# A long-sequence attention and MLP kernel on eight cores: a weight load split in two, two key transposes moved, filler matmuls added

**Profile.** How to read it: one execution, slowest core, us unless ns; L and a number is a source line. 1 busy time by engine, 2 the same in 40 slices (tenths; PEclk the granted TensorE clock), 3 DMA queues, 4 the chain that set the end, 5 groups by cost and what they waited for, 6 DMA issues and landing times.

```text
span 390.2 us, 6148 instructions; the slowest of 8 cores (384.9 to 390.2 us)
## 1 busy us (share of the span) xinstructions
PE 354.8 (91%) x2264; PEld 160.3 (41%) x2264; DVE 234.4 (60%) x534; ACT 279.5 (72%) x331; POOL 23.4 (6%) x48
## 2 busy tenths in 40 slices
PE   2679988999999999999899999699958999999993
PEld 1344332223332322333223333123214888888883
DVE  4687388655696554574493281138739776756445
ACT  2539789899999999999899999759964442212130
POOL 2001000101000001000000030030050000000000
PEclk9988999999999999999999999969997999999998
DMA  6602936849559878355927569669049200000001
GB/s 179 176 24 94 182 104 149 206 136 203 131 118 166 197 154 185 122 122 125 155 72 134 106 120 276 134 160 331 8 116 363 74 3 0 0 2 0 2 4 57
DMA packets 35406, 47.72 MB, mean 122 GB/s; under 512 B 10079, under 2 KB 25774, under 8 KB 35370
## 3 DMA queue, kind: packets, MB, share of 16 engines
q1 hardware_dynamic: 29610, 27.92, 35.4%
q0 software_dynamic: 5088, 18.75, 15.7%
q10 hardware_dynamic: 672, 0.59, 0.5%
HBM read 30.91 MB, written 14.45 MB: 116 GB/s over the span
## 4 chain that ended last, share of the span: by engine, by line
PE 72%; DVE 11%; DMA 7%; ACT 4%; issue 4%; SPq 0%; ACTq 0%; DVEq 0%
PE PS L744 27%; PE PS L736 19%; PE PS L973 15%; PE PS L956 4%; ACT PB L788 3%; DMA KSD<-khl 2%; PE PS L518 2%; DMA qTb<-qb 2%; PE PS L509 2%; DMA KSL<-KSD 2%; DMA xo<-in_xo 1%; PE PS L565 1%; DVE TP L390 1%; ACT xq L1470 1%; PE PS L982 1%
## 5 line engine op out<-in xcount | busy, mean ns | idle before, releaser
L788 ACT ACTIVATE PB<-PS 128x1024 f32<-128x1024 f32 x256 | 238.6, 1067 | 14.6 <-PE PS L736 13.9
L744 PE MATMUL PS<-PB,values 128*17 128x512 f32 x1024 | 136.5, 605 | 0.9 <-ACT PB L788 0.9
L736 PE MATMUL PS<-QSL,KSL 49*128 49x512 f32 x512 | 100.3, 462 | 8.6 <-DMA KSL<-KSD 4.5
L736 PEld LDWEIGHTS PS<-QSL,KSL 49*128 49x128 f32 x512 | 42.5, 188 | 124.8 <-ACT PB L788 114.7
L1034 ACT ACTIVATE hf_r<-PS,s 128x512 f32<-128x512 f32 x16 | 10.8, 690 | 45.8 <-PE PS L973 45.8
L744 PEld LDWEIGHTS PS<-PB,values 128*17 128x17 f32 x1024 | 17.1, 95 | 39.2 <-issue 36.2
L973 PE MATMUL PS<-hidden_b_r,h_r 128*128 128x512 f32 x128 | 29.3, 390 | 0.0
L973 PE MATMUL PS<-hidden_a_r,h_r 128*128 128x512 f32 x128 | 29.2, 389 | 0.0
L617 DVE CAST khl<-PS 128x512 fp32r<-128x512 f32 x15 | 10.4, 691 | 31.0 <-PE PS L518 25.7
L608 DVE SCALAR_TENSOR_TENSOR xq<-PS,mx,alpha 128x256 f32<-128x256 f32 x32 | 13.9, 479 | 21.7 <-PE PS L509 21.5
L973 PEld LDWEIGHTS PS<-hidden_a_r,h_r 128*128 128x128 f32 x128 | 24.0, 188 | 5.0
(11 more groups left out here) (163 smaller groups left out, 302.6 us busy)
## 6 DMA issues: line engine op xcount, KB each, us to landing
h_r<-in_mlp POOLq DMA_DIRECT2D x16, 512.0 KB, 11.2
KSD<-khl SPq DMA_DIRECT2D x30, 256.0 KB
KSL<-KSD SPq DMA_DIRECT2D x30, 256.0 KB, 5.4
VSD<-values POOLq DMA_DIRECT2D x8, 544.0 KB, 4.3
KSL<-KSD SPq DMA_DIRECT2D x30, 128.0 KB, 5.8
w_r<-in_mlp POOLq DMA_DIRECT2D x6, 512.0 KB, 7.2
xg<-in_x POOLq DMA_DIRECT2D x5, 512.0 KB, 6.6
xg<-in_x SPq DMA_DIRECT2D x3, 512.0 KB, 4.2
```

What stands on the lines that cost most here:

```text
L736: ins = pe.matmul(PS[:, 2 * slot + e, :], KSL[r, key_slot, kt % 16 * P:(kt % 16 + 1) * P], QSL[r, g, :], start=True, stop=True, tile_posit ...
L744: ins = pe.matmul(ACC[i * 32:i * 32 + VW, :], V17[:, TQ * g + 2 * e + odd, unit, :], probs[odd][:, e * QW:(e + 1) * QW], start=unit == 0, ...
L788: act.activation(PB[:, pair % RING, :], PS[:, slot:slot + 2, :].rearrange("p a b -> p (a b)"), ACT.Exp).then_inc(probs_ready, 1)
```

**Timings so far.**

| what | before |
|---|---|
| median time | 392.44 us |
| profiled execution, its own time | 392.5 us |
| its span, slowest core (5) | 390.2 us |
| spans of cores 0 to 7 | 388.4, 386.4, 384.9, 389.2, 384.9, 390.2, 389.0, 385.5 us |
| PE busy | 354.8 us (91%) |
| ACT busy | 279.5 us (72%) |
| DVE busy | 234.4 us (60%) |
| ACT exponential, line 788 | 238.6 us, 256 of 1,067 ns, 14.6 us idle before them |
| PE scores, line 736 | 100.3 us; of the idle before them, 4.5 us on the DMA KSL<-KSD |

**Computes.**

```python
# x: 1 x 4096 x 256, 16 heads of 16, rank 32
proj = quant4(x) @ ternary_weight(Wqkv_w).T + Wqkv_b
q = proj.reshape(B, N, h, dk).transpose(0, 2, 1, 3)
k = v = proj.reshape(B, h, N, dk)
q, k = rotary(q, N), rotary(k, N)
ql, kl = q @ U, k @ U
y = softmax(einsum('bhnr,bhmr->bhnm', ql, kl) / sqrt(dk)) @ v
x = layernorm(x + quant4(y as B x N x d) @ ternary_weight(Wo_w).T)
# MLP, ternary weights, hidden width 1024
t = silu(tlin(x, w1, s1)) * tlin(x, w2, s2)
t = gelu(tlin(t, h1, ...)); t = gelu(tlin(t, h2, ...))
out = layernorm(x + tlin(t, w3, s3))
```

**Change tried.** In the table, the two transposes of the last tokens' keys, (KT_, 0, 7) and (KT_, 1, 7), go from units 102 and 106 to units 100 and 105; the fold (FO, 0, 5) goes from 100 to 102. The five 512 KB pieces of the first weight lot were issued together, behind the last store of values. Now three of them (w pieces 0 and 1, h piece 3) are issued once the last tokens' input buffer is used and the first key half of group 6 has landed; the values' store follows, and the last two pieces (h 0 and 1) behind it, under the old conditions. The filler matmuls before the first direct tile go from 4 to 11, and 7 new ones stand before the transposes of the second set of tokens, (XT, 0, 0).

```diff
--- before.py
+++ after.py
@@ -72,7 +72,7 @@
             48: (PR, 1, 4), 52: (KT_, 0, 4), 56: (FO, 0, 2), 61: (KT_, 1, 4), 64: (PR, 0, 5), 65: (PR, 1, 5),
             69: (KT_, 0, 5), 72: (KT_, 1, 5), 76: (WS, 0, 0), 78: (FO, 0, 3), 79: (PR, 0, 6), 80: (PR, 1, 6),
             83: (KT_, 0, 6), 87: (WT, 0, 0), 89: (FO, 0, 4), 91: (KT_, 1, 6), 94: (PR, 0, 7), 96: (PR, 1, 7),
-            100: (FO, 0, 5), 102: (KT_, 0, 7), 106: (KT_, 1, 7), 116: (FO, 0, 6)}
+            100: (KT_, 0, 7), 102: (FO, 0, 5), 105: (KT_, 1, 7), 116: (FO, 0, 6)}
 VECTOR_AT = {0: [(QUANTISED, 1, 0)], 5: [(ROTATE, 1, 0)], 8: [(ROTATE, 1, 1)], 9: [(QUERIES, 0, 0)], 12: [(QUANTISE, 2, 0)],
              17: [(ROTATE, 2, 0)], 20: [(QUANTISE, 3, 0)], 28: [(ROTATE, 2, 1)], 32: [(ROTATE, 3, 0)],
              35: [(QUERIES, 0, 1)], 36: [(ROTATE, 3, 1)], 38: [(QUANTISE, 4, 0)], 48: [(ROTATE, 4, 0)],
@@ -86,7 +86,7 @@
 assert len(USE) == len(ORDER)
 
 BANK = [BANKS_BEFORE[_k] if _k < len(BEFORE) else 7 for _k in range(len(ORDER))]
-WARMED = {(PR, 0, OWN): 2, (PR, 0, 0): 3, (Q0, 0, OWN): 2, (KD, 0, 0): 4}
+WARMED = {(PR, 0, OWN): 2, (PR, 0, 0): 3, (Q0, 0, OWN): 2, (KD, 0, 0): 11, (XT, 0, 0): 7}
 BANK_BEFORE = [max([_j for _j in range(_k) if BANK[_j] == BANK[_k]], default=-1) for _k in range(len(ORDER))]
 
 
@@ -888,12 +888,15 @@
         def load_first_layers(pool):
 
 
+            pool.wait_ge(x_used, TURN[G - 1] + 1)
+            pool.wait_ge(setup_full, USE[QG, 1, OWN] + 1)
+            pool.wait_ge(k_in[(G - 2) % 2][0], 64 * ((G - 2) // 2))
+            load_pieces(pool, 0, (0, 1), first_lot_in)
+            load_pieces(pool, 1, (3,), first_lot_in)
             store_values(pool, G - 1)
-            pool.wait_ge(x_used, TURN[G - 1] + 1)
             pool.wait_ge(setup_full, USE[PR, 1, G - 1] + 1)
             pool.wait_ge(k_in[(G - 2) % 2][1], 64 * ((G - 2) // 2 + 1))
-            load_pieces(pool, 0, FIRST_LOT[0], first_lot_in)
-            load_pieces(pool, 1, FIRST_LOT[1], first_lot_in)
+            load_pieces(pool, 1, (0, 1), first_lot_in)
 
             for i in range(2):
                 pool.wait_ge(k_out[i], 32 * G)
```

**Forecast.** Through the attention ScalarE's exponentials were the limit, closely followed by TensorE. Core 6 ends at 384.6 us; with 2.3 us between span and time 386.9 us, less 0.5 us for the fillers 386.4 us, range 383.7 to 390.0 us.

**After the run.** New time over old: 0.988, so faster.

The changed kernel takes 388.06 us (median of 4 runs, 387.46 to 389.05) against 392.16 us before, 4.1 us or 1.0% less by the medians: the ratio is 0.988, 95% interval 0.9848 to 0.9912, so 1.2% faster, within the 2% band. The profiled execution took 387.5 us, 5.0 us less than that of before.

The account below looks back on a forecast made before the run.

Parts of the forecast that it names:

- the 2% band: Whole kernel: a time within 2% of before, chance 0.81; faster by over 2% had 0.17, slower 0.02.
- The place and the currency: Start of group 7: scores wait for keys, TensorE idles 4.48 us on core 5; closing this gives ScalarE's idle time.
- The step that failed: Before group 7: store some 3.9 us sooner, plus one microsecond of the 17.3 from fewer weights beside it, ends the wait.
- the earlier transpose: Before group 7 on core 5: the transpose takes the fold's old place, so the keys' store goes out 3.9 us sooner.
- the lighter traffic beside the store: At group 7's key store: 1.5 of 2.5 MB of weights no longer run beside it; one microsecond needed, several expected.
- The term that was too large: ScalarE idle time around group 7 removed: core 5 from 390.2 to 384.0 us, core 6 from 389.0 to 384.6 us.
- strongest case for the other side: Early pieces move the wait to an earlier unit; fillers overrun holes by about 1.5 us each: 394 us, no separate chance.
- The start: First direct tile and scores: seven more fillers (1.8 us) fit a 1.95 us hole, may keep the clock up; 0.5 us.

Follow-up runs that it names:

- whole lot late: The kernel before, with the whole first weight lot (2.5 MB) issued only once the first half of group 7's keys has landed: 398.31 us, ratio 1.0136.

**Why the prediction was right, and where a step was not.**

**The main cause.** The kernel got 1.2% faster because dividing the weight lot took 1.5 of 2.5 MB from beside the memory trip of the keys of the last attention group, so that they arrive when the scores want them. With the lot's division alone the kernel takes 0.9933 of the time before (0.9903 to 0.9963); with the transposes moved alone 0.9991, with the fillers alone 0.9994. Both of the latter intervals contain 1. ScalarE's idle time after 200 us, on average of the cores, says the same more sharply: 4.1 us before, 0.45 us with the lot's division alone, 3.8 us with the transposes alone, 4.4 us with the fillers alone, 0.6 us with the whole change.

**The place and the currency held.** The prediction took the wait at the head of group 7 as the one hole that the change acts on, and ScalarE's idle time as what it is worth. ScalarE's idle time after 200 us fell from 4.1 to 0.6 us on average, from 6.15 to 0.87 us on core 5, whose span fell by 5.1 us. The MLP starts 4.2 us earlier on average. The part behind it is unchanged: 87.7 us on core 5 before, 87.9 us after.

**The step that failed: what each part is worth.** The prediction counted the earlier transpose as a full 3.9 us towards closing the wait, and the lighter traffic beside the store as needing only 1 us more, though it expected several. The runs turn that round. Moved alone, the transposes brought the store 3.6 us forward and lengthened the time from its issue to the load's from 9.1 to 12.9 us; the load was issued at 245.75 instead of 245.61 us, and nothing was gained. With the lot divided alone that time was 6.0 us, the load was issued at 242.4 us, and of ScalarE's idle time 0.45 us was left. With both it is issued at 239.6 us: the earlier store does arrive earlier once 1.5 MB are out of its way, but little idle time was left for it to remove. The forecast held in spite of this step because its sum asked only whether the wait closes, and not what closes it.

**Why an earlier store was no earlier.** With no weights beside it, the same 512 KB store takes 5.4 us from its issue to the load's, and its first packets move 1.0 to 1.5 us after the issue on every core. In the kernel before, some microseconds behind the 2.5 MB, it takes 9.1 us and the first packets come after 3.0 to 5.5 us; right behind them, with the transposes moved alone, 12.9 us and 4.5 to 6.0 us. On core 6 with the transposes moved alone the store is issued at 231.99 us, but SyncE's queue moves one packet before 237 us, while the weights' queue moves 1.63 MB in 230 to 237 us. In 237 to 242 us both queues move, 0.27 MB of the store and 1.34 MB of weights. In the kernel before the store of that core is issued at 237.80 us, and its first packets come in 242 to 243 us. The Trainium skill, page "DMA: Bandwidth & Descriptors", section "Queues, rings and completion order", says that each DMA engine goes round between the queues that have work for it and drains a whole packet from one before it switches. These traces agree in that both queues move from 237 us on, though the store's part was a sixth of the bytes. What holds the first packets back for that long is not shown by any run.

**The term that was too large.** The prediction took all of ScalarE's idle time off each core, so that they draw level at 384.6 us at most, and expected 386.4 us in all; the gain was 4.1 us against 6.0. Core 5 ended at 385.1 and core 3 at 385.0 us, and in the other three executions of the changed kernel the slowest core took 385.0, 386.1 and 386.6 us. On core 5 the trip was not shortened (17.3 us from store to first score in both kernels): the two late pieces were issued at 235.2 us, beside it, and the load took 11.2 us to the first score instead of 7.6. There 0.56 us of wait stayed, which cost ScalarE nothing, and a wait of 1.24 us for the keys of group 7's second half came new; the 0.87 us that ScalarE still idles are behind that one. And the early pieces slowed the store of group 6's second half from 5.4 to 10.2 us on average, which on core 3 opened a new hole: 1.57 us on TensorE, 3.05 us on ScalarE with the low clock behind it (0.60 in 238 to 241 us). The prediction's strongest case for the other side had two halves. One was the wait moving to an earlier unit: it came, on one core in this execution, at 1.57 us where the same core had waited 3.87 us for group 7's keys before. The other, fillers that overrun their holes, did not come.

**The start.** The prediction counted 0.5 us for the fillers. They fit in their hole, and the exponentials start 0.6 us sooner on average, but 0.3 us of it is left at 76 us, and the time with the fillers alone is 0.9994 of before. On core 5 the low clock only moved, from 27-33 us to 33-37 us, behind a new wait of TensorE for ScalarE; on average of the cores the granted clock rose from 0.68 to 0.99 in the first stretch and fell from 0.78 to 0.73 in the second. Why no more than 0.3 us came of it is open.

**What is open.** Whether the moved transposes add anything once the lot is divided: the two kernels that differ in that alone are at 0.9933 (0.9903 to 0.9963) and 0.9899 (0.9861 to 0.9938), and these intervals overlap. Their medians, on the same chip, are 389.49 and 389.45 us, which speaks for nothing added. The whole change is at 0.988 (0.9848 to 0.9912), measured on another occasion; whether the difference from these two is real is not shown.

**What to carry to other kernels.**

When a small transfer on the critical path runs beside a bulk load, ask first what is in flight when it is issued: issuing it 3.6 us earlier bought nothing behind 2.5 MB of weights, and taking 1.5 MB away from it bought over half of the gain by the times, and removed the idle time by itself. A bulk load has to go somewhere: before choosing its place, list every trip of small data that it can land beside, with the slack of each. Here the trip of group 6's second half had about 5 us of slack on core 3 (its keys were there by 230.44 us, when the weights that wait for them were issued; they are wanted near 235.4 us, an estimate from the changed kernel, which wanted them at 233.99 us while 1.4 us ahead). A place after the first half's keys cost up to 9.35 us at the second half's.

**What the runs showed of the hardware.**

- The store of a half's keys (512 KB, issued by SyncE) took 5.4 us with no weights beside it, on every core, and up to 13.7 us right behind 2.5 MB issued by GpSimd. Two issuing engines did not keep the transfers apart. The store's first packets came 1.0 to 1.5 us after its issue with no weights beside it, 3.0 to 5.5 us in the kernel before, and 4.5 to 6.0 us right behind the weights.
- With 6 MB of weights issued around it, a load of keys that with no weights beside it (group 7's first half in the same run) delivers its keys 7.8 us after its issue took 21.6 us.
- After 9.35 us of idle time at 262 to 276 us the granted clock was 0.52 in 270 to 278 us (core 7, whole lot late), so the hole costs more than its length. Fillers ahead of one hole moved the low clock behind the next on core 5 (0.72 to 0.95 in 27 to 33 us, 1.00 to 0.50 in 33 to 37 us), and not on all cores.

```profile
core 7: us, PE busy (x) PEld busy (x) DVE busy (x) ACT busy (x) POOL busy (x), PEclk, DMA share, GB/s
...
262.00:270.00 8.00, 4.55 (x34) 1.52 (x30) 0.69 (x1) 5.84 (x7) 0.00 (x0) 1.00 1.08 306
270.00:278.00 8.00, 2.10 (x10) 0.47 (x10) 7.05 (x13) 1.02 (x1) 0.00 (x0) 0.52 1.18 321
```
